# Attention block: the rows of the softmax maximum moved by two transfers a half instead of four

## The edit

The four parts of a query tile's maxima are put in another order: row tile, part, head instead of head, part. The rows of the two heads of one row tile then lie together for each part, and one transfer moves 4 rows into 2 partitions of the stack, both heads side by side. The 64 transfers become 32, and each half's units wait for 2 of them instead of 4.

```diff
-        max_parts = sb("max_parts", [P, TT, GROUP, MAX_PARTS], BF16)
+        max_parts = sb("max_parts", [P, TT, 2, MAX_PARTS, 2], BF16)
...
-        ROWS_IN = 16 * GROUP
+        ROWS_IN = 16 * 2
...
                 sp.wait_ge(rows_out, n * 2 + half + 1)
-                for head in range(GROUP):
-                    r, s = head // 2, head % 2
+                for r in range(2):
                     first = ROW * r + MAX_ROW * (PARTS + 1) + FEATURE
-                    sp.dma_start(q_stack[n % NBUF][first:first + MAX_PARTS + PARTS:PARTS + 1, s, cols].bitcast(F32),
-                                 max_rows[MAX_PARTS * head:MAX_PARTS * (head + 1), cols]).then_inc(rows_in, 16)
+                    sp.dma_start(q_stack[n % NBUF][first:first + MAX_PARTS + PARTS:PARTS + 1, :, cols].bitcast(F32),
+                                 max_rows[2 * MAX_PARTS * r:2 * MAX_PARTS * (r + 1), cols]).then_inc(rows_in, 16)
...
-                        max_parts[:, 4 * half + t, :, :].rearrange("p h a -> p (h a)"), ident_bf[:])
+                        max_parts[:, 4 * half + t, :, :, :].rearrange("p r a s -> p (r a s)"), ident_bf[:])
...
-                nc.gpsimd.tensor_copy(max_parts[:, tiles, :, 0], low).then_inc(hi_own, 1)
+                low = low.rearrange("p t (r s) -> p t r s", r=2)
+                nc.gpsimd.tensor_copy(max_parts[:, tiles, :, 0, :], low).then_inc(hi_own, 1)
                 pool.wait_ge(hi_own, m * 2 + half + 1)
-                nc.gpsimd.tensor_tensor(max_parts[:, tiles, :, 1], low, max_parts[:, tiles, :, 0], ALU.subtract
+                nc.gpsimd.tensor_tensor(max_parts[:, tiles, :, 1, :], low, max_parts[:, tiles, :, 0, :], ALU.subtract
                                         ).then_inc(max_split, 1)
```

## The program it belongs to

```python
q, k, v = ...  # (x @ W), rotated; k and v repeated for 4 query heads each
scores = jnp.einsum('bhqd,bhkd->bhqk', q, k) * scale
scores = scores + slopes[:, None, None] * dist
scores = jnp.where(causal, -jnp.inf, scores)
weights = jax.nn.softmax(scores, axis=-1)
out = jnp.einsum('bhqk,bhkd->bhqd', weights, v)
```

## The kernel as it stood

| | before |
|---|---|
| time, median of 3 | 363.16 us (362.26 to 363.86) |
| the profiled execution | 362.38 us, span 360.6 us |
| PE (TensorE) busy | 315.8 us, 88% |
| DVE (VectorE) busy | 256.4 us, 71% |
| ACT (ScalarE) busy | 211.6 us, 59% |
| POOL (GpSimd) busy | 28.6 us, 8% |
| mean granted TensorE clock | 0.953 |

### Profiler output for the unedited kernel

One profiled execution on the slowest core, in us unless ns is written; L12 is line 12 of the kernel. 1 busy time (PEld: TensorE's weight loads), 2 busy tenths in 40 slices (PEclk: granted clock), 3 DMA queues, 4 the chain that ended last, 5 costly groups with the idle time before them and its releaser, 6 DMA issues.

```text
span 360.6 us, 7094 instructions
## 1 busy us (share of the span) xinstructions
PE 315.8 (88%) x2800; PEld 175.3 (49%) x2800; DVE 256.4 (71%) x391; ACT 211.6 (59%) x393; POOL 28.6 (8%) x51
## 2 busy tenths in 40 slices
PE   2999689796998999899899899899899699989855
PEld 2657355543344345445435445445445345468843
DVE  4796376988788788787787788688878100377775
ACT  3334213533477777777777877777777766453721
POOL 2011026430000000000000000000000000000020
PEclk9998899966599999999999999999999969999999
DMA  7968796866100800700620440250000000000007
GB/s 249 379 257 262 205 312 228 187 221 150 26 4 5 176 0 5 172 9 2 135 45 4 95 83 4 66 114 4 4 2 4 4 0 2 0 2 0 2 0 234
DMA packets 16849, 32.91 MB, mean 91 GB/s; under 512 B 1968, under 2 KB 7216, under 8 KB 16816
## 3 DMA queue, kind: packets, MB, share of 16 engines
q1 hardware_dynamic: 16544, 31.41, 31.9%
q10 hardware_dynamic: 272, 1.05, 0.7%
HBM read 22.23 MB, written 12.58 MB: 97 GB/s over the span
## 4 chain that ended last, share of the span: by engine, by line
PE 63%; DVE 16%; ACT 6%; DMA 6%; issue 4%; SPq 3%; POOL 1%; POOLq 0%; ACTq 0%; DVEq 0%
PE unit_ps L583 19%; PE unit_ps L550 13%; PE slot_ps L473 12%; DVE neg_max L1254 5%; PE unit_ps L419 4%; ACT probs L942 4%; PE slot_ps L620 2%; DVE neg_max L1257 2%; PE slot_ps L482 2%; PE unit_ps L620 2%; PE unit_ps L561 2%; DMA x_sb<-in_x 2%; DMA k_stack<-k_all 1%; SPq L331 1%; DMA q_stack<-max_rows 1%
## 5 line engine op out<-in xcount | busy, mean ns | idle before, releaser
L942 ACT ACTIVATE probs<-unit_ps 128x512 f32<-128x512 f32 x288 | 158.0, 596 | 69.6 <-PE unit_ps L550 35.8
L1254 DVE TENSOR_REDUCE neg_max<-slot_ps 128x2 f32<-128x1024 f32 (+1 forms) x128 | 143.5, 1153 | 28.2 <-PE slot_ps L473 16.1
L473 PE MATMUL slot_ps<-k_stack,q_stack 64*128 64x512 f32 (+3 forms) x384 | 75.2, 428 | 12.0 <-DVE neg_max L1254 4.5
L550 PE MATMUL unit_ps<-q_stack,k_stack 64*128 64x512 f32 (+3 forms) x384 | 72.7, 416 | 12.6 <-ACT probs L942 7.9
L583 PE MATMUL unit_ps<-probs,v_all 128*32 128x512 f32 (+3 forms) x768 | 81.6, 514 | 0.0
L473 PEld LDWEIGHTS slot_ps<-k_stack,q_stack 64*128 64x128 f32 x384 | 35.4, 194 | 52.1 <-issue 21.8
L550 PEld LDWEIGHTS unit_ps<-q_stack,k_stack 64*128 64x128 f32 x384 | 34.7, 193 | 51.8 <-ACT probs L942 47.4
L1257 DVE TENSOR_REDUCE neg_max<-slot_ps 128x4 f32<-128x512 f32 (+1 forms) x32 | 29.8, 953 | 11.3 <-PE slot_ps L482 10.6
L482 PE MATMUL slot_ps<-masks_sb 64*128 64x64 bf16 (+1 forms) x384 | 24.6, 207 | 0.0
L583 PEld LDWEIGHTS unit_ps<-probs,v_all 128*32 128x32 f32 x768 | 16.6, 110 | 15.0 <-ACT probs L942 6.6
L561 PE MATMUL unit_ps<-masks_sb 64*128 64x128 bf16 (+1 forms) x320 | 21.4, 213 | 0.0
(11 more groups left out here) (124 smaller groups left out, 299.3 us busy)
## 6 DMA issues: line engine op xcount, KB each, us to landing
q_stack<-q_all SPq DMA_DIRECT2D x14, 512.0 KB, 7.1
q_all<-early SPq DMA_DIRECT2D x12, 512.0 KB, 3.9
k_stack<-k_all SPq DMA_DIRECT2D x14, 256.0 KB, 7.6
x_sb<-in_x SPq DMA_DIRECT2D x4, 512.0 KB, 7.2
out_y<-x_sb SPq DMA_DIRECT2D x8, 256.0 KB, 3.0
ropeq_sb<-in_rope_q SPq DMA_DIRECT2D x2, 768.0 KB, 9.6
k_all<-early SPq DMA_DIRECT2D x12, 128.0 KB, 4.2
wmod_sb<-in_w_mod ACTq DMA_DIRECT2D x1, 1024.0 KB, 7.8
```

The lines of the kernel that those rows point to most:

```text
L473: mm = nc.tensor.matmul(ps[:, at:at + width], q_stack[buf][rows, s, tile * P:(tile + 1) * P], k_stack[buf][rows, lo:hi], start=(i == 0), s ...
L550: last[r] = nc.tensor.matmul(banks[r][:, at:at + width], k_stack[buf][rows, kt * P:(kt + 1) * P], q_stack[buf][rows, s, q_lo:q_lo + width] ...
L942: nc.scalar.activation(probs[:, place(u), :], unit_ps[:, u % 3, :], ACT.Exp).then_inc(unit_exp, 1)
L1254: nc.vector.tensor_reduce(into[:, :, heads[0]], bank[:, :, 0:width], AX.X, ALU.max, negate=True).then_inc(slot_max, 1)
```

## Expected

TensorE was taken to bound the attention stages, at 88% of the span. 1.1 + 1.3 + 1.9 = 4.3 us off 363.16, a little less as something else ends last, gave 359.2 us; range 357.4 to 361.8 us.

## On the chip

New time over old: 0.9736, so faster.

| | before | after |
|---|---|---|
| median of 4 runs | 363.49 us (362.26 to 363.86) | 353.26 us (350.38 to 355.50) |
| ratio | | 0.9736, 95% interval 0.9694 to 0.9779 |
| profiled execution, span | 362.38, 360.6 us | 350.38, 348.6 us |
| PE, DVE, ACT busy | 315.8, 256.4, 211.6 us | 311.3, 256.1, 210.8 us |
| mean granted clock | 0.953 | 0.971 |

The change made the kernel 10.2 us faster, 2.6%, and the interval says 8.0 to 11.1 us. The forecast was 4 us. The profiled execution of the new kernel is its fastest, so its span differs from before by more (12.0 us) than the medians do.

The account below looks back on a forecast made before the run.

Parts of the forecast that it names:

- the forecast's sum of 4.3 us: Whole kernel: 1.1 us at the last group's wait, 1.3 in groups 1 and 2, 1.9 from the clock.
- Everywhere else the transfers have slack, so nothing is gained.: TensorE's waits outside group 1, group 2 and the last group: the transfers were claimed to end early enough, gain zero.
- Two issues less: SyncE's row transfers: last issue 1.2 us earlier, landing time unchanged; 1.1 us gained at the last group's wait.
- The forecast for groups 1 and 2: TensorE's waits there allow 1.2 and 0.8 us; VectorE may take back a third, leaving 1.3 us together.
- The clock: Behind the last group's wait: 2.5 us lost at the lower clock; staying up, three chances in four, is worth 1.9 us.
- The rival, that the clock falls there anyway: Last group: the clock falls despite the shorter wait, giving 361 us; the clock staying up had three chances in four.
- The other side: The four-row transfer lands over 1.2 us later and the clock stays low longer, about 365 us; slower given 0.05.

## Review

### Why the prediction was wrong

Right in direction, less than half in size: the forecast was 359.2 us (4.0 us less than before), and the kernel took 353.26 us, 10.2 us less.

**The main cause.** SyncE issues the transfers of the maximum's rows one behind the other, about 0.6 us each, and TensorE's first score matmul of each second half waits for the last of them in seven groups out of eight. With two transfers instead of four it starts 0.95 us earlier in each of groups 3 to 6, 0.80 us in group 2 and 1.34 us in group 1: 5.9 us together by the distances between row copies. In the last group 1.0 us of the wait goes, and with it a stretch at half clock: 2.6 us. That is 8.5 us, inside the interval of 8.0 to 11.1. Against the forecast's sum of 4.3 us it is 3.7 more in groups 3 to 6, 0.8 more in groups 1 and 2, and 0.4 less in the last group.

**The step that failed: "Everywhere else the transfers have slack, so nothing is gained."** It was read from the line of TensorE's waits that names the transfer, 4.3 us in three places. Groups 3 to 6 had the same wait, 1.03 to 1.05 us each, under ScalarE's name, because an exponential that nobody waited for ended as the rows landed. With two transfers in these groups alone, the time from their second row copy to the next group's first fell from 19.46 to 18.55 us each, 3.7 us of the kernel, and the idle time was gone. The trace of before could have told it. The program asks for the exponentials up to unit 8, which ended at 173.66 us, and the matmul started at 174.70, 4.21 us after the row copy, as late to 0.01 us as in group 2 and in the last group, where the transfer was named. The last of the four issues started at 172.89 us, and the 1.67 us to the release and 0.14 us from there to the matmul, read in the last group, give 174.70 as well.

**The size of one wait.** Two issues less were put at 1.2 us with the same landing. The start of the last issue does come forward by that: 1.81 us behind the first became 0.65. But the larger transfer takes longer from there to the release (1.87 instead of 1.67 us by the chains of waits), so 0.95 us is left. The forecast for groups 1 and 2, 1.3 us with a third taken back by VectorE, was too low: 2.1 us came. VectorE took back next to nothing, since the matmuls started 1.40 and 0.84 us earlier and the distances shrank by 1.34 and 0.80. Of group 1's 1.34 us some 0.36 came without the change to its second half: with two transfers in the first halves and group 0 only, it was that much shorter.

**The clock was read rightly for the last group.** The forecast gave it three chances in four that a shorter wait in the last group keeps the clock up, 1.9 us on average. Wait and clock together brought 2.6 us in the two traces against 3.0 forecast. With the wait shortened in the last group alone it was 3.2 us, so the clock that stays up is worth some 1.6 to 2.2 us, where the forecast had 2.5. The rival, that the clock falls there anyway, is out: with two transfers in the last group alone it stayed at 1.00 (wait 1.10 us, 3.2 us less from there to the end), and with a wait of 1.61 or 1.99 us it fell to 0.50. In an earlier group a wait of 2.06 us left the clock at 1.00, so the reading holds for this place only.

**The other side did not come.** The forecast's way to a slower kernel was a larger transfer that takes over 1.2 us longer to land; it took 0.2 us longer. The order of the maximum's parts is free: with four transfers in the new order the kernel took 363.0 us beside 363.13. Nor is it SyncE's relief: with two idle transfers issued behind the real ones the kernel took 355.1 us, and with them ahead 359.6, beside 363.1 and 363.0 for the kernel before.

**What stays open.** Some 1.7 us of the measured medians' difference are beyond the 8.5. The four runs of the kernel before in that comparison lay between 362.3 and 363.9 us, while its 32 later ones spread over 358.3 to 369.1, so the interval of 8.0 to 11.1 is probably too narrow. The kernel with idle transfers behind, whose real transfers are those of the change, was 8.0 us below the kernel before by the medians. In the profiled execution 3.5 us are gained ahead of group 1's second row copy. There the kernel before ran at half clock twice (71 to 78 and 85 to 98 us) and the changed one once (85 to 95), and the kernel with idle transfers behind reached that copy at 115.65 us, later than the kernel before (112.95). So that lead belongs to the execution; whether a part of the 1.7 us is more than scatter was not settled.

### What to carry to other kernels

When several small transfers release one wait, count the time their engine takes to issue them in a row; 0.6 us each can be the longest link. Merging them paid in seven of eight rounds of the loop here, always in the second half, and 0.52 us of other issues put ahead of them took 0.55 us of it back. Check a named releaser against what the program waits for. If the awaited instruction ended long before the start, another wait holds it. Then add the landing time of a transfer, read where the profile names it, to the last issue's start: where the sum meets the start of the matmul, the transfer held it. An idle stretch of TensorE may cost a stretch at half clock behind it, so price both, each at its own place.

### What the runs showed of the hardware

- On SyncE a transfer of two rows of 2 KB took 0.56 us to issue when it wrote to two partitions of the stack, and one of four rows 0.61 us in the changed kernel (0.62 and 0.65 where both forms are in one kernel). Two rows of 2 KB into device memory took only 0.23 to 0.26 us. So the bytes alone do not set the time of an issue.
- From the last issue's start to the release, the chains show 1.67 us for the 4 KB transfer and 1.87 us for the 8 KB one. The Trainium skill ("DMA: Bandwidth & Descriptors", section "Anatomy of one DMA") puts the fixed part of a DMA that GpSimd issues near 2.0 us and mostly on the completion. These traces, for DMAs issued by SyncE, agree in so far as most of the time does not grow with the bytes: twice as many cost 0.2 us more. How it divides between setup and completion they do not show.
- Behind idle times of 1.03, 1.04 and 1.10 us in the last group the clock stayed at 1.00. Behind 1.61 and 2.06 us it fell to 0.50 for some 3.5 us, and behind 1.98 and 1.99 us for some 7 us. Elsewhere it stayed at 1.00 behind 1.42 us (group 1) and 2.06 us (group 5). In those groups TensorE also works at the slots of the next group, which the last group has not; that this makes the difference is not shown.
